# A chain of four mixed blocks on one core: gated tiles loaded in three transfers, key masks read from their bank, the first top-k tile made between the last outputs

### What does this kernel compute?

```python
x = x + attention_0(layernorm(x), ctx)
x = x + ffn_0(layernorm(x))            # top-2 of 8 experts
x = x + block_1(layernorm(x), ctx)     # sparse attention, FiLM, S4D by FFT, FFN
x = x + ffn_1(x)

def ffn_0(x, Wg, W1, b1, Wo, bo):
    topk_val, topk_idx = top_k(softmax(x @ Wg.T), 2)
    comb = ...                          # the two weights, normalised
    for e in range(8):
        a, b = split(x @ W1[e].T + b1[e])
        out += ((a * sigmoid(b)) @ Wo.T + bo) * comb[..., e:e+1]

def block_1(x_text, x_vision, ...):
    Q, K = x_text @ Wq, x_vision @ Wk   # 4 heads of 32
    scores = Q @ K.T / sqrt(32), masked
    topv, topi = top_k(scores, 32)
    attn_mean = scatter(softmax(topv), topi).mean(heads)
    c_t = (attn_mean @ (x_vision @ Wv)) * text_mask
    x = layernorm(x_text, g_norm_in, b_norm_in)
    x = x * (1 + gate * scale_in(c_t)) + gate * shift_in(c_t)
    y = s4d(x)
    ...
    return layernorm(xt + ffn(xt), g_norm_out, b_norm_out)
```

### What was edited?

The gated rows of the first four token tiles come in three transfers a row set (tile 0, tile 1, tiles 2 and 3) in place of two (tile 0, tiles 1 to 3), and the load of the next four is released by tile 1 in place of tile 3. The key product is made before the expert slots, stays in its PSUM bank, and is masked from there by VectorE in the last slot; the copy by ScalarE falls away. The transposes of the first two tiles of the third block stand between the outputs of tiles 12 and 13, and the first scores between the outputs of tiles 14 and 15. The last two residual adds, their statistics and the aggregate of the second sequence stand inside the first top-k tile. GpSimd adds the closing bias of the first six tiles only when the last gated sum is there, computes the reciprocal roots of the second sequence inside its first two attention steps, and the normalisations of the second sequence on ScalarE come in steps 3 to 6 in place of 1 to 4.

```diff
@@ -236,8 +236,7 @@
         wqk = rc.take(KD, NB, SW)
 
         kb1 = rc.take(NB, SW)
-        rc.take(KD, NB * S2)
-        k1T = rc.take(NB * S2)
+        rc.take(3, NB * S2)
         maskrow = rc.take(SW).bitcast(BF16).rearrange("p (b n) -> p b n", b=NB)
         Sc, Rk, Ex = rc.take(2, SW), rc.take(2, SW), rc.take(2, SW)
         tmask = rc.take(NT)
@@ -447,19 +446,19 @@
                         rowsb = scr_g[(k * NT + 4 * i) * P:(k * NT + 4 * i + 4) * P, :]
                         load(sp, yg[i][:, k, :, :], rowsb.rearrange("(t p) n -> p t n", p=P), f"gy{i % 2}")
 
-                for tiles, signal in ((slice(0, 1), "gy_first"), (slice(1, 4), "gy0")):
+                for tiles, signal in ((slice(0, 1), "gy_first"), (slice(1, 2), "gy1"), (slice(2, 4), "gy0")):
                     for k in range(NSEL):
                         rowsb = scr_g[k * NT * P:(k * NT + 4) * P, :].rearrange("(t p) n -> p t n", p=P)
                         load(sp, yg[0][:, k, tiles, :], rowsb[:, tiles, :], signal)
 
-                sp.wait_ge(s["prepC_v"], 2)
-                sp.wait_ge(s["gy0"], 32)
+                sp.wait_ge(s["prepC_v"], 4)
+                sp.wait_ge(s["gy1"], 32)
                 load_gated(1)
 
                 sp.wait_ge(s["gy0"], 32)
                 load_gated(2)
 
-                sp.wait_ge(s["gy1"], 32)
+                sp.wait_ge(s["gy1"], 64)
                 sp.wait_ge(s["sum_ready"], 4)
                 load_gated(3)
                 sp.wait_ge(s["k_out"], 64)
@@ -742,6 +741,9 @@
                 ins.then_inc(s["table_ps"], 1)
                 if "C" in stages:
                     film_rows(1)
+                    for c in range(2):
+                        ins = mm(bank(4, NB * S2), wk1[:, c, :], ctxT[:, c, :], c == 0, c == 1)
+                    ins.then_inc(s["prepC_ps"], 1)
                 pe.wait_ge(s["route_ready"], 1)
                 pe.wait_ge(s["w1all_in"], 16 * (NE + 6))
                 pe.wait_ge(s["b1r_ready"], 6)
@@ -794,17 +796,32 @@
                                 ins = mm(o, Pi[half_rows, w, :], Qi[half_rows, w, :], False, True)
                         ins.then_inc(s["k_ps"], 1)
             if "C" in stages:
-                for c in range(2):
-                    ins = mm(bank(4, NB * S2), wk1[:, c, :], ctxT[:, c, :], c == 0, c == 1)
-                ins.then_inc(s["prepC_ps"], 1)
                 pe.wait_ge(s["g_ready"], ST)
                 pe.wait_ge(s["k_sb"], 2 * KCH)
-                pe.wait_ge(s["prepC_v"], 4)
+                pe.wait_ge(s["prepC_v"], 3)
                 for b in range(NB):
                     for g in range(2):
                         mm(bank(4 + 2 * b + g, SW), wq1[:, g * P:(g + 1) * P], kb1[:, b, :], True, True)\
                             .then_inc(s["prepC_ps"], 1)
-                pe.wait_ge(s["prepC_sb"], 11)
+                pe.wait_ge(s["prepC_sb"], 10)
+                pe.wait_ge(s["prepC_v"], 4)
+
+                def turn_u(n):
+                    pe.wait_ge(s["u_ready"], n + 1)
+                    if n >= 2:
+                        pe.wait_ge(s["uT_sb"], n - 1)
+                    for k in range(KD):
+                        ins = pe.transpose(ps[:, n % 2, k * P:(k + 1) * P], U[:, n, k * P:(k + 1) * P], ident[:])
+                    ins.then_inc(s["uT_ps"], 1)
+
+                def scores(n):
+                    pe.wait_ge(s["uT_sb"], n + 1)
+                    if n >= 2:
+                        pe.wait_ge(s["sC_read"], n - 1)
+                    mm(bank(2 + n % 2, SW), onerow, maskrow[0:1, n // TB, :], True, False)
+                    for k in range(KD):
+                        ins = mm(bank(2 + n % 2, SW), uT[:, n % 2, k, :], wqk[:, k, n // TB, :], False, k == KD - 1)
+                    ins.then_inc(s["sC_ps"], 1)
 
                 for T in range(NT + 1):
                     if T < NT:
@@ -822,23 +839,11 @@
                         for f in range(4):
                             ins = mm(ps[:, 6 + n % 2, 0:D], GT[:, n % 2, f, :], wof[:, f, :], f == 0, f == 3)
                         ins.then_inc(s["oB_ps"], 1)
-
...
+                    if T == NT - 3:
+                        turn_u(0)
+                        turn_u(1)
+                    elif T == NT - 1:
+                        scores(0)
 
                 def b1_folded(first, end):
 
@@ -852,9 +857,6 @@
                     if end == HID1 // P:
                         ins.then_inc(s["b1p_ps"], 1)
 
-                turn_u(0)
-                turn_u(1)
-                scores(0)
                 for step in range(NT + 1):
                     if step + 2 < NT:
                         turn_u(step + 2)
@@ -1331,8 +1333,6 @@
                         for mag in (Pr, Qr):
                             a.activation(mag, mag, ACT.Exp).then_inc(s["mag_ready"], 1)
             if "C" in stages:
-                a.wait_ge(s["prepC_ps"], 7)
-                copy(k1T[:, :], bank(4, NB * S2)).then_inc(s["prepC_sb"], 1)
                 for b in range(NB):
                     for g in range(2):
                         a.wait_ge(s["prepC_ps"], 8 + 2 * b + g)
@@ -1346,7 +1346,22 @@
                     a.activation(U[:, b * TB + t, :], X[:, b * TB + t, :], ACT.Identity, bias=nmU[:, t:t + 1], scale=rstd[:, t:t + 1])\
                         .then_inc(s["u_ready"], 1)
 
+                def put_uT(n):
+                    a.wait_ge(s["uT_ps"], n + 1)
+                    if n >= 2:
+                        a.wait_ge(s["sC_ps"], n - 1)
+                    copy(uT[:, n % 2, :, :].rearrange("p k c -> p (k c)"), ps[:, n % 2, 0:D]).then_inc(s["uT_sb"], 1)
+
+                def put_scores(n):
+
+                    a.wait_ge(s["sC_ps"], n + 1)
+                    a.activation(Sc[:, n % 2, :], bank(2 + n % 2, SW), ACT.Copy, scale=1.0 / math.sqrt(DH1))\
+                        .then_inc(s["sC_read"], 1)
+
                 for T in range(NT):
+                    if T == NT - 2:
+                        put_uT(0)
+                        put_uT(1)
                     a.wait_ge(s["sumT_ps"], T + 1)
                     if T >= 2:
                         a.wait_ge(s["oB_ps"], T - 1)
@@ -1355,18 +1370,6 @@
                         norm_u(0, 2 * (T - TB - 4))
                         norm_u(0, 2 * (T - TB - 4) + 1)
 
...
                 def put_spectrum(i, at=5):
                     a.wait_ge(s["xf_ps"], i + 1)
                     copy(XS0[:, i // 2, i % 2, :, :].rearrange("p j n -> p (j n)"), bank(at)).then_inc(s["xf_sb"], 1)
@@ -1377,8 +1380,6 @@
                         a.wait_ge(s["maskC"], 3)
                     copy(AT[0:S2, T * P:(T + 1) * P], ps[0:S2, 4, 0:P]).then_inc(s["AT_sb"], 1)
 
-                put_uT(0)
-                put_uT(1)
                 put_scores(0)
                 for n in range(NT + 1):
                     if n < NT:
@@ -1422,9 +1423,9 @@
                             copy((KS0r, KS0i)[T // 4][:, T % 4, :], ps[:, 5, 0:D]).then_inc(s["ks_sb"], 1)
                         elif TB < T < NT - 3:
                             put_spectrum(T - TB - 1)
-                        if 1 <= n <= 4:
-                            norm_u(1, 2 * (n - 1))
-                            norm_u(1, 2 * (n - 1) + 1)
+                        if 3 <= n <= 6:
+                            norm_u(1, 2 * (n - 3))
+                            norm_u(1, 2 * (n - 3) + 1)
                         a.wait_ge(s["film_ps"], T + 1)
                         if T >= 2:
                             a.wait_ge(s["xin_ready"], T - 1)
@@ -1655,7 +1656,7 @@
                 p.memset(AT[BIAS_ROW:BIAS_ROW + 1, :], 1.0).then_inc(s["maskC"], 1)
                 p.wait_ge(s["maskC"], 3)
 
-                def rstd_u(b):
+                def rstd_c(b):
                     p.wait_ge(s["lnC_stats"], b + 1)
                     own.done(p.tensor_scalar(rstd[:, 0:TB], mv[:, 0:TB, 1], EPS, None, ALU.add))
                     own.done(p.tensor_scalar(nmU[:], mv[:, 0:TB, 0], -1.0, None, ALU.mult))
@@ -1665,6 +1666,7 @@
                     p.tensor_tensor(nmU[:], nmU[:], rstd[:, 0:TB], ALU.mult).then_inc(s["lnC_rstd"], 1)
                     p.wait_ge(s["lnC_rstd"], b + 1)
 
+                def rstd_u(b):
                     r0, r1_ = rstd[:, 0:TB], rstd[:, TB * (b + 1):TB * (b + 2)]
                     own.done(p.tensor_tensor(r1_, r0, r0, ALU.mult))
                     own.settle()
@@ -1675,6 +1677,7 @@
                     p.tensor_tensor(r1_, r1_, neghalf[:, 0:TB], ALU.pow).then_inc(s["lnU_rstd"], 1)
                     p.wait_ge(s["lnU_rstd"], b + 1)
 
+                rstd_c(0)
                 rstd_u(0)
                 p.wait_ge(s["k_in"], 32)
                 p.tensor_tensor(KL[0:1, 0, :], KL[0:1, 0, :], rows[0:1, DSKIP, :], ALU.add).then_inc(s["maskC"], 1)
@@ -1682,10 +1685,10 @@
                     p.wait_ge(s["u_ready"], n + 1)
                     p.tensor_tensor(X[:, n, :], X[:, n, :], rows[:, BNO, :], ALU.add).then_inc(s["xbE"], 1)
 
-                for n in range(TB):
```

(79 more changed lines are left out.)

### Where does the old version spend its time?

One profiled execution on the slowest core, in us unless ns is written; L12 is line 12 of the kernel. 1 busy time (PEld: TensorE's weight loads), 2 busy tenths in 40 slices (PEclk: granted clock), 3 DMA queues, 4 the chain that ended last, 5 costly groups with the idle time before them and its releaser, 6 DMA issues.

```text
span 751.8 us, 11010 instructions
## 1 busy us (share of the span) xinstructions
PE 665.1 (88%) x3448; PEld 379.5 (50%) x3448; DVE 544.7 (72%) x1669; ACT 321.1 (43%) x708; POOL 379.3 (50%) x471
## 2 busy tenths in 40 slices
PE   6798998889899899999769689968998999989995
PEld 4434545734355453545357444433543564747684
DVE  5778787584993866744558789999976795763575
ACT  2655764413828365462213568777112311031221
POOL 3866775226888787875203557887400121111232
PEclk9999998669999999999979979999798999999999
DMA  8950000502122122213588000120100000000011
GB/s 220 350 190 1 1 1 1 177 24 78 67 81 85 64 77 73 85 63 102 145 306 316 1 1 2 45 69 1 56 1 0 1 0 1 0 0 1 0 50 64
DMA packets 32989, 52.66 MB, mean 70 GB/s; under 512 B 8743, under 2 KB 21482, under 8 KB 32676
## 3 DMA queue, kind: packets, MB, share of 16 engines
q1 hardware_dynamic: 27652, 36.36, 14.6%
q0 software_dynamic: 4992, 15.34, 6.0%
q10 hardware_dynamic: 288, 0.26, 0.1%
HBM read 36.48 MB, written 15.47 MB: 69 GB/s over the span
## 4 chain that ended last, share of the span: by engine, by line
PE 51%; DVE 26%; ACT 8%; POOL 6%; issue 5%; DMA 3%; SPq 1%; POOLq 0%; DVEq 0%; ACTq 0%
PE ps L493 47%; DVE arena L2303 5%; DVE arena L2293 4%; DVE arena L1796 4%; POOL arena L1589 2%; ACT L1312 2%; DVE kp L1796 1%; DVE arena L2141 1%; PE ps L552 1%; PE ps L815 1%; DMA arena<-scr_g 1%; ACT arena L1132 1%; DVE arena L2078 1%; ACT L1326 1%; POOL kp L1583 1%
## 5 line engine op out<-in xcount | busy, mean ns | idle before, releaser
L493 PE MATMUL ps<-arena 64*32 64x32 f32 (+9 forms) x2346 | 483.2, 394 | 13.1 <-ACT arena L1132 4.4
L493 PEld LDWEIGHTS ps<-arena 64*32 64x32 f32 (+6 forms) x2346 | 228.5, 152 | 198.8 <-issue 165.5
L1132 ACT ACTIVATE arena<-ps 128x512 f32<-128x512 f32 (+6 forms) x248 | 119.2, 497 | 199.4 <-PE ps L493 86.0
L344 POOL TENSOR_SCALAR rstd<-mv 128x1 f32<-128x1 f32 (+2 forms) x32 | 13.0, 408 | 187.3 <-DVE mv L338 178.4
L2141 DVE TENSOR_TENSOR arena<-ps,arena 128x512 f32<-128x512 f32 x39 | 26.9, 689 | 70.1 <-ACT arena L1312 68.2
L1627 POOL DMA_INDIRECT scr_g<-arena,destU x39 | 49.8, 1277 | 37.2 <-DVE arena L2141 29.2
L1618 POOL DMA_INDIRECT arena<-scr_z,idsU x39 | 49.9, 1279 | 20.6 <-PE ps L755 8.2
L1312 ACT ACTIVATE arena<-ps 128x512 f32<-128x512 f32 x39 | 23.3, 598 | 83.0 <-PE ps L493 82.9
L1480 ACT ACTIVATE arena<-ps,b1p 128x512 f32<-128x512 f32 x32 | 22.0, 687 | 75.8 <-PE ps L493 75.8
L2303 DVE MATCH_REPLACE8 arena<-arena 128x77 f32<-128x77 f32 x256 | 54.0, 219 | 0.0
L1796 DVE TENSOR_TENSOR arena<-arena 128x1024 f32<-128x1024 f32 (+8 forms) x42 | 43.4, 1034 | 0.8
(11 more groups left out here) (232 smaller groups left out, 1001.4 us busy)
## 6 DMA issues: line engine op xcount, KB each, us to landing
arena<-in_w1t SPq DMA_DIRECT2D x8, 1024.0 KB, 13.0
arena<-scr_g SPq DMA_DIRECT2D x6, 1024.0 KB, 9.8
scr_z<-arena SPq DMA_DIRECT2D x4, 512.0 KB, 3.7
arena<-in_c_dftf SPq DMA_DIRECT2D x1, 2048.0 KB, 17.8
arena<-in_L_xattn_W SPq DMA_DIRECT2D x2, 1024.0 KB, 6.5
out<-X SPq DMA_DIRECT2D x14, 128.0 KB, 1.7
arena<-scr_g SPq DMA_DIRECT2D x2, 768.0 KB, 7.3
X<-in_x SPq DMA_DIRECT2D x2, 512.0 KB, 4.6
```

The source lines that it names most:

```text
L493: return pe.matmul(o, l, r, start=first, stop=final)
L1132: return a.activation(o, i, ACT.Copy)
```

### How fast was the old version?

| | us |
|---|---|
| median of 3 executions | 754.9 |
| lowest and highest | 754.08, 758.65 |
| the profiled execution: its own time | 753.58 |
| the profiled execution: its span | 751.8 |
| TensorE busy | 665.1 |
| VectorE busy | 544.7 |
| GpSimd busy | 379.3 |
| ScalarE busy | 321.1 |

### What happened to the run time?

Change in run time: -0.49%.

The kernel after takes 750.5 us in the median of 20 executions (744.69 to 754.93), the kernel before 754.05 us (749.69 to 759.78). The ratio is 0.9951, with a 95% interval of 0.9931 to 0.9971: 3.5 us less by the medians, 0.5%. The profiled execution took 746.35 us, at the lower end of its kind, while that of before (753.58 us) lay at the middle of its own. So the two profiles must not simply be subtracted from end to end.

A forecast was written before the change was run, and what follows sets the result against it. TensorE (about 2.2 us a tile in the output projection), then VectorE (6.1 us a tile in the top-k), set the end. Gains of 4.3, net 1.0 and 1.0 us gave 754.9 - 6.3 = 748.6 us, range 744.5 to 752.8.

The forecast's parts named there:

- The three terms: Gains summed around the gated tiles and top-k: tile 1's load 4.3 us, late sum and top-k net 1.0, ScalarE's normalisations 1.0.
- tile 1 no longer waits for a three-tile transfer: Gated loads: loaded alone, tile 1 lands near 376 us, removing most of VectorE's 5.09 us idle time; 4.3 us gained.
- keep the queue full: Gated loads: the next load, released by tile 1, keeps the DMA queue full; part of the 4.3 us gain.
- The late sum and the earlier top-k: Output tail: late bias and shortened tail start the top-k 3.3 us earlier relative to tile 13; net 1.0 us.
- residual adds and statistics placed into the first top-k tile: First top-k tile: two residual adds, two statistics and the aggregate, formerly in idle time, cost 2.3 us.
- GpSimd's bias adds made the sum of tile 14 slow: Last gated sums: bias coincides with a 2.45 us sum (others 0.75); moved later, TensorE's 1.66 us wait goes.
- The normalisations on ScalarE: Top-k near 445 us: moved two steps later, they end VectorE's 1.19 us wait for scores; 1.0 us gained.
- The way to the other side: Attention: GpSimd's root groups, about 2.9 us each, delay the top-k; with tiles 2 and 3 4.3 us late, 759 us.
- The masked keys: Before the gated sums: masking of the keys was already hidden behind the first transfer, so nothing is gained.
- the gain of the stretch does reach the end: Gated tiles and top-k: both stretches lie on the chain of waits, so time gained there should reach the end.
- the second term: Output tail: bias after the last sum and a shortened tail, less work added to the first top-k tile; net 1.0 us.
- the first and the third: Tile 1 loaded alone, 4.3 us; ScalarE's normalisations two steps later, ending a VectorE wait in the top-k, 1.0 us.

### Why was the prediction right in its sum and wrong in some of its steps?

The prediction was 748.6 us, within 744.5 to 752.8, most likely within 1% of before. The time came out at 750.5 us, 0.5% below before, inside the range. The gain by the medians, 3.5 us, is little over half of the 6.3 us that the prediction added up, while the traces hold 6.0 us. In what follows, the first gated load is the first DMA that brings the experts' gated rows back for the sixteen token tiles (0 to 15), and positions are counted from it, in three profiles of each kernel. The three terms, taken from the traces:

- **The main cause: tile 1 no longer waits for a three-tile transfer.** The prediction said that tile 1, loaded alone, gains 4.3 us. The transposes of tile 1 start 7.2 us behind the first gated load in place of 11.3 us: 4.1 us. With the old two transfers put back and all else as changed, tile 13 falls back from 37.6 to 41.7 us, behind the old place (41.1 us), and VectorE's wait for tile 1 is 5.62 us again. So the term was right at its root, though the three transfers and the earlier release of the next load were only tested together. The step that failed is that the load of the next four tiles, released earlier, would keep the queue full and the lead safe: at tile 13, 3.5 us were left (41.1 less 37.6). In part the lead meets the next transfer. VectorE waited for tile 4 not at all, 0.8 us and not at all in the three profiles of the kernel after. It waited 1.8 us in the profile of the kernel before with only the three transfers and the earlier release, where TensorE idled 1.92 us, ran at a mean granted clock of 0.57 after that, and lost the whole lead. In the two profiles without this wait the way from tile 1 to tile 13 took 30.2 and 30.3 us in place of 29.9, so some tenths went in another way that no run isolates.
- **The late sum and the earlier top-k.** The prediction said that the top-k starts 3.3 us earlier relative to tile 13, less 2.3 us for residual adds and statistics placed into the first top-k tile, 1.0 us net. The distance from the transposes of tile 13 to the first max of the top-k fell from 13.06 to 9.12 us, the same in all three profiles of after: 3.9 us. With GpSimd's bias adds early again it was 10.59 us, so the late bias is worth 1.5 us of this and the new order of the tail 2.5 us. The first top-k tile grew as forecast: from the first max to the first weighing (the reciprocal of the sums of exponentials on VectorE) it takes 9.82 us (426.05 less 416.23) in place of 7.53 (432.54 less 425.01), 2.3 us more. Net 1.6 us. That GpSimd's bias adds made the sum of tile 14 slow was an inference from their coincidence. It was right: with the adds early again, and all else as changed, the sum took 2.46 us beside them in place of 0.75, and TensorE waited 1.25 us. The Trainium skill, "SBUF — State Buffer", section "Who interferes with whom", says that a VectorE instruction with two inputs in SBUF contends with a GpSimd instruction that reads SBUF. The traces agree: the slowed sum has two such inputs, and VectorE's add with one operand in PSUM stayed at 0.42 us beside two later bias adds of before. The multiplication ahead of the slow sum, which reads one tile from SBUF, also grew beside the bias adds, from 0.47 to 0.85 us.
- **The normalisations on ScalarE.** The prediction said 1.0 us for moving them two steps back, because VectorE's wait of 1.19 us for the scores would go. This step failed. The wait fell only to 0.83 us, since ScalarE now stood idle 0.48 us for TensorE's modulation product, whose copy comes ahead of that of the scores, and a wait of 0.60 us appeared two tiles later, where the normalisations now stand. ScalarE did them there at 447.89 us, 1.08 us long, right ahead of the exponentials and the scores that VectorE waited for. TensorE was late there too: the reciprocal roots that GpSimd now computes between two attention products (the last, at 439.45 us, 1.67 us long) held the third product's first step to 441.20 us, and its transposes waited 0.24 us for it. The way to the other side that the prediction named, roots between the attention products, was thus real, but small; its two groups took 2.6 us each, not 2.9. From the first max to the fifth weighing the kernel took 36.8, 36.3 and 36.7 us in three profiles, 34.3 us on average without the 2.3 us of the added work, in place of 34.6 us in the mean of three of before. These 0.3 us do not come from the normalisations. They go with a wait that the prediction left out: inside the third top-k tile VectorE makes an addition for the spectrum of the S4D filter, and waits there for TensorE's product. This wait was 1.84, 1.72 and 1.49 us before and 0.97, 0.47 and 0.87 us after. TensorE started this product and the modulation behind it, ten matmuls together, at a granted clock of 0.50 in both kernels, and the clock rose to 1.00 sooner after; why it did is not shown. In the run with the bias adds early again, where the normalisations had moved too, the ten matmuls took 7.26 us as before (7.27), the wait was 1.73 us, and the same way took 35.3 us without the added work, 0.6 us more than before. So the new order by itself gained nothing in that execution, and the 0.3 us are luck with the clock.
- **The masked keys.** The prediction said nothing would come of it, and no wait shows that it did: in both kernels VectorE's sums begin on the landing of tile 0.

3.5, 1.6 and 0.3 us make 5.4 us, and the sixteenth and last weighing comes 5.5 us sooner (150.9 in place of 156.4 us behind the first load). From the first gated load to the end of the span the kernel takes 374.6, 375.0 and 374.7 us in place of 380.8, 380.6 and 380.9, which is 6.0 us less and close to the 6.3 us forecast. So in these profiles the gain of the stretch does reach the end, as the prediction assumed; the other half microsecond came later, in stages that the change leaves alone. That this sum came so near is partly luck, as the second term came out larger and the first and the third smaller. Nor is it sure that a gain reaches the end: with the old two transfers put back, the last weighing was still 1.6 us sooner than before, but the end came at 380.6 us, beside a lower mean clock of TensorE in the 80 us around and behind the last tiles (0.87 in place of 0.89).

**What stays open.** The medians differ by 3.5 us only, with an interval of 2.2 to 5.2 us (0.29% to 0.69% of 754). Two further measurements of the unchanged kernel after gave ratios of 0.992 and 0.9964, which is 6.0 and 2.7 us. The profiled executions scatter ahead of the stretch: the first gated load stood between 369.9 and 373.7 us in three profiles of after and between 370.9 and 374.0 us in three of before, and that shift explains almost all of the difference between executions of one kernel (4.15 us of time, 3.75 us of shift). This cannot make one kernel slower than the other on average unless the shift is larger after, which these profiles do not show. Two other ways are open. Slower executions than the profiled ones may lose part of the lead at tile 4, as the one with only the three transfers and the earlier release did. With tile 4 loaded on its own the wait was absent, but the time was 748.96 us beside 748.93 us for the unchanged kernel measured beside it, which speaks for neither. Or some executions may lose a part later to the lower clock, as the profile with the old transfers put back did. About 2.5 us thus lie between the traces and the medians of the first measurement with no shown cause.

### What carries over to other kernels?

When a transfer is cut so that the first piece arrives earlier, the lead is only as large as the next transfer allows: follow the first wait behind the one removed, and count its idle time together with any slower matmuls after it. Work placed into a gap of one engine should be charged where it is done, as the adds inside the first top-k tile were, and that part of a sum can be forecast to a tenth of a microsecond from single durations. When a stretch gets shorter, list all its waits in both kernels before the gain is put down to the one that was meant: here the intended wait gave back what it gained, and another shrank beside it. Where executions start a stretch at different times, count from an event at its start, and take a profile of each kernel more than once before the two are subtracted.

### What did the runs show of the hardware that was not expected?

With only the three transfers and the earlier release, an idle time of 1.92 us of TensorE in a dense stretch was followed by a mean granted clock of 0.57 over the next 4 us, so that eight matmuls took 3.29 us in place of 1.89. Shorter waits were followed by a granted clock of 1.00: one of 1.66 us for the slow sum in the kernel before, one of 1.25 us in the kernel with the early bias, and one of 0.87 us for a late tile 4 in a profile of the kernel after. After an idle time of 7.15 or 7.16 us in the three profiles of the kernel after, the first ten matmuls for the filter's spectrum and the modulation took 6.50, 6.00 and 6.40 us; they started at a granted clock of 0.50, and it rose to 1.00 at different moments. The slow sum repeats precisely: 2.45, 2.46 and 2.46 us in three profiles of the kernel before and 2.46 us in the kernel with the early bias, in the first and the last beside four GpSimd adds of 2.95 and 2.97 us together.
